# Expert weights laid out by feature and split on GpSimd during the second attention, with the router in steps of 512 rows ahead of the expert jobs

### Which function is being tuned?

```python
# masked attention, 16 heads of 16 features
scores = jnp.einsum('bhqd,bhkd->bhqk', Qh, Kh) * SCALE
scores = jnp.where(mask == 0, jnp.float32(1e-20), scores)
A = jax.nn.softmax(scores, axis=-1)
out = jnp.einsum('bhqk,bhkd->bhqd', A, Vh)
...
# experts
scores = jax.nn.softmax(x_flat @ gate_w.T, axis=-1)
_, topk_ids = jax.lax.top_k(scores, 2)
w = scores * in_topk
g, u = (gu[..., :I], gu[..., I:])              # I = 352
h = jax.nn.silu(g) * u
expert_out = jnp.einsum('nei,ehi->neh', h, experts_down)
out = jnp.einsum('neh,ne->nh', expert_out, w)
shared = jax.nn.silu(x_flat @ shared_gate_w.T) * (x_flat @ shared_up_w.T) @ shared_down_w.T
out = out + jax.nn.sigmoid(x_flat @ shared_expert_gate_w.T) * shared
```

### What was edited?

The host lays the expert weights out by feature (10 experts, the shared one counted as two, 2,176 columns each), so that no transposes are needed. During the second attention SyncE loads them in eight groups, and GpSimd scales each group and splits it into the two parts, in four pieces of three operations, one operation a round. To make room, DVE writes the masked scores straight into the tiles of the weights, where ACT takes the exponential in place, and the negated maxima have four buffers. The router's eight steps of 512 rows stand alone ahead of the jobs. The sums that give the places follow job 1, all 64 scatters stand in one row behind them, and two of the second half's shared jobs are moved ahead of the routed ones. The low parts of the hidden values go from GpSimd to DVE, the high parts of the tokens from GpSimd to ACT. The tiles for the job results and the gathered rows lie in the router's. Runs of removed lines are shown as "...".

```diff
+        def expert_weights(stack):
+            n = NX * XW
+            XG, XC = B // 2, NX * XW // (B // 2) // 4
+            xw_loaded, xw_split, xw_up, wr_loaded = sem("xw_loaded"), sem("xw_split"), sem("xw_up"), sem("wr_loaded")
+            t = {"xw": [sb(f"xw{i}", [P, n], F16, stack=stack) for i in (HI, LO)],
+                 "wr": sb("router_w", [P, KT, 9], stack=stack)}
...
+            def load(sp, g):
+                sp.dma_start(t["xw_raw"][:, :], a["experts_t"][:, bass.ds(g * (n // XG), n // XG)]).then_inc(xw_loaded, 16)
+            def sync(sp, it):
+                sp.wait_ge(xw_split, 12 * (it + 1))
+                load(sp, it + 1)
+            def set_up(pool):
+                nc.gpsimd.memset(t["xw_up"][:, :], W_UP).then_inc(xw_up, 1)
+                pool.wait_ge(xw_up, 1)
+            def split(pool, it, n_):
+                i = n_ % 16
+                if i >= 12:
+                    return
+                g, j = it + n_ // 16, i // 3
+                raw = t["xw_raw"][:, j * XC:(j + 1) * XC]
+                hi, lo = (w[:, bass.ds(g * (n // XG) + j * XC, XC)] for w in t["xw"])
+                if i % 3 == 0:
+                    pool.wait_ge(xw_loaded, 16 * g + 16)
+                    nc.gpsimd.tensor_tensor(raw, raw, t["xw_up"][:, :].broadcast_to((P, XC)), ALU.mult).then_inc(xw_split, 1)
+                elif i % 3 == 1:
+                    wait_apart(pool, xw_split, 12 * g + i)
+                    nc.gpsimd.tensor_copy(hi, raw).then_inc(xw_split, 1)
+                else:
+                    pool.wait_ge(xw_split, 12 * g + i)
+                    nc.gpsimd.tensor_tensor(lo, raw, hi, ALU.subtract).then_inc(xw_split, 1)
...
+                xw_load(sp, 0)
+                xw_load_router(sp)
...
-                rounds(pool, [(1, low_v), (1, widen), (4, low_heads)])
+                rounds(pool, [(1, low_v), (1, widen), (4, low_heads), (2, lambda it, n: xw_split(pool, it, n))])
...
+                        ins = nc.scalar.activation(t["w"][n % NW][:, g, :], t["w"][n % NW][:, g, :], ACT.Exp,
+                                                   bias=t["negmax"][:, n % NW, g:g + 1],
...
                 def maxima(it, n):
-                    if n >= 2:
-                        dve.wait_ge(exp_done, it * NB2 + n - 1)
                     wait_apart(dve, s_ps, it * NB2 + n + 3)
                     for g in range(GC):
-                        part = (slice(None), g // 2, slice((g % 2) * S, (g % 2 + 1) * S))
                         ins = nc.vector.tensor_tensor_reduce(
-                            t["ms"][n % 2][part], psum[:, (n % 2) * 2 + g // 2, (g % 2) * S:(g % 2 + 1) * S],
+                            t["w"][n % NW][:, g, :], psum[:, (n % 2) * 2 + g // 2, (g % 2) * S:(g % 2 + 1) * S],
                             t["keep"][:, g % 2, :], 1.0, LOWEST, ALU.mult, ALU.max,
                             accum_out=t["max"][:, n % 2, g:g + 1])
                     ins.then_inc(masked, 1)
                     dve.wait_ge(masked, it * NB2 + n + 1)
-                    nc.vector.tensor_scalar(t["negmax"][:, n % 2, :], t["max"][:, n % 2, :], -1.0, None, ALU.mult
+                    nc.vector.tensor_tensor(t["negmax"][:, n % NW, :], t["none"][:, :], t["max"][:, n % 2, :], ALU.subtract
...
+            UP, DOWN = KT * FI, 2 * KT * FI
+            MID = 2
+            jobs = [("shared", 0, c) for c in range(CH)] + [("shared", 1, c) for c in range(MID)] + \
+                   [("routed", 0, j) for j in range(NJ)] + [("shared", 1, c) for c in range(MID, CH)]
+            first_routed, first_tail = CH + MID, CH + MID + NJ
...
+                t["y"] = [x[:, 0, :].rearrange("p (a d) -> p a d", a=2) for x in t["xs"]]
+                t["yg"] = [x[:, :, :].rearrange("p (i k) d -> p i k d", i=2) for x in t["xn"]]
...
+                    if n < CH:
+                        sp.wait_ge(xn_split, n // 2 + 1)
...
-                sp.wait_ge(xn_split, 2 * NS)
-                sp.wait_ge(experts_set, 1)
+                sp.wait_ge(xn_split, 1)
...
+                    pool.wait_ge(x_hi, s + 1)
                     hi, lo = (t["x"][:, s * TS:(s + 1) * TS, i * D:(i + 1) * D] for i in (HI, LO))
...
+                    nc.gpsimd.tensor_tensor(lo, t["xn"][s % 2][:, :, :], hi, ALU.subtract).then_inc(xn_split, 1)
...
+                for t_ in range(NT):
+                    scatter(t_)
+                for i in range(2):
+                    pool.wait_ge(y_stored[i], 16 * ((NJ + 1 - i) // 2))
+                for c in range(CH):
                     gather(c)
...
             def tensor(pe, t):
...
+                def transposes(s):
+                    pe.wait_ge(xn_ready, s + 1)
+                    for kt in range(KT):
+                        for j in range(TS):
+                            ins = nc.tensor.transpose(psum[:, 2 * (s % 2) + kt, j * P:(j + 1) * P],
+                                                      t["xn"][s % 2][:, j, kt * P:(kt + 1) * P], ident[:, :])
+                    ins.then_inc(xt_ps, 1)
+                transposes(0)
+                transposes(1)
+                for s in range(NS):
+                    pe.wait_ge(xt_sb, s + 1)
+                    if s >= 2:
+                        pe.wait_ge(l_sb, s - 1)
+                    for j in range(TS):
                         for kt in range(KT):
...
+                            ins = nc.tensor.matmul(psum[:, 4 + s % 2, j * 16:j * 16 + NE + 1],
+                                                   t["xs"][s % 2][:, kt, j * P:(j + 1) * P],
+                                                   t["wr"][:, kt, :], start=(kt == 0), stop=(kt == KT - 1))
+                    ins.then_inc(l_ps, 1)
+                    if s + 2 < NS:
+                        transposes(s + 2)
...
-                        for dst, w in ((g[f], "wg"), (u[f], "wu")):
+                        for dst, w in ((g[f], 0), (u[f], UP)):
                             for kt in range(KT):
                                 for k, (pw, px) in enumerate(SPLIT):
-                                    ins = nc.tensor.matmul(dst[0:m], t[w][pw][:, bass.ds(e * GATE + kt * FI + lo, m)],
+                                    ins = nc.tensor.matmul(dst[0:m], t["xw"][pw][:, bass.ds(e * XW + w + kt * FI + lo, m)],
...
+                    if n == 1:
+                        places()
+                    if n == first_routed:
+                        pe.wait_ge(experts_set, 1)
...
+                def exps(s):
+                    act.wait_ge(step, 10 * s + 2)
+                    ex = t["ex"][:, s * TS:(s + 1) * TS, :]
+                    nc.scalar.activation(ex, ex, ACT.Exp).then_inc(exp_done, 1)
+                for s in range(NS):
+                    act.wait_ge(xt_ps, s + 1)
+                    if s >= 2:
+                        act.wait_ge(l_ps, s - 1)
+                    nc.scalar.copy(t["xs"][s % 2][:, :, :], psum[:, 2 * (s % 2):2 * (s % 2) + 2, :]).then_inc(xt_sb, 1)
+                    nc.scalar.copy(t["x"][:, s * TS:(s + 1) * TS, 0:D], t["xn"][s % 2][:, :, :]).then_inc(x_hi, 1)
+                    if s >= 1:
+                        exps(s - 1)
+                exps(NS - 1)
...
+                def shifted(s):
+                    rows = slice(s * TS, (s + 1) * TS)
+                    dve.wait_ge(l_ps, s + 1)
+                    nc.vector.tensor_copy(t["lg"][:, rows, :],
+                                          psum[:, 4 + s % 2, 0:64].rearrange("p (j n) -> p j n", j=TS)[:, :, 0:NE + 1]
+                                          ).then_inc(l_sb, 1)
+                    dve.wait_ge(l_sb, s + 1)
+                    small(nc.vector.tensor_reduce(t["mx"][:, rows], t["lg"][:, rows, 0:NE], X, ALU.max))
+                    small(nc.vector.tensor_tensor(t["ex"][:, rows, :], t["lg"][:, rows, 0:NE],
+                                                  t["mx"][:, rows].unsqueeze(2).broadcast_to((P, TS, NE)), ALU.subtract))
+                def ranked(s):
+                    rows = slice(s * TS, (s + 1) * TS)
+                    ex = t["ex"][:, rows, :]
+                    dve.wait_ge(exp_done, s + 1)
+                    small(nc.vector.tensor_reduce(t["sum"][:, rows], ex, X, ALU.add))
+                    small(nc.vector.reciprocal(t["mx"][:, rows], t["sum"][:, rows]))
+                    small(nc.vector.tensor_tensor(ex, ex, t["mx"][:, rows].unsqueeze(2).broadcast_to((P, TS, NE)), ALU.mult))
+                    of_j, of_i = ex.unsqueeze(2).broadcast_to(pair), ex.unsqueeze(3).broadcast_to(pair)
+                    small(nc.vector.tensor_tensor(t["gt"][:, :, :, :], of_j, of_i, ALU.is_gt))
+                    small(nc.vector.tensor_tensor(t["eq"][:, :, :, :], of_j, of_i, ALU.is_equal))
+                    small(nc.vector.tensor_tensor(eq, eq, tri, ALU.mult))
+                    small(nc.vector.tensor_tensor(t["gt"][:, :, :, :], t["gt"][:, :, :, :], t["eq"][:, :, :, :], ALU.add))
+                    small(nc.vector.tensor_reduce(t["rank"][:, rows, :], t["gt"][:, :, :, :], X, ALU.add))
```

(155 more changed lines are left out.)

173 lines of the change are left out of this document (17 added, 156 removed).

### What does the profiler show before the change?

The page is one execution under the profiler, slowest core; times in us unless marked ns, Lnnn a source line. Parts: engine busy times, 40 slices in busy tenths (PEclk is TensorE's granted clock), DMA queues, the critical chain, the costliest instruction groups (busy, mean ns, idle before and its releaser), DMA issues.

```text
span 2580.3 us, 75399 instructions
## 1 busy us (share of the span) xinstructions
PE 1966.8 (76%) x28615; PEld 1521.0 (59%) x28615; DVE 1639.2 (64%) x3935; ACT 1327.1 (51%) x3412; POOL 809.7 (31%) x651
## 2 busy tenths in 40 slices
PE   2264789888988956866775758788785849899995
PEld 1133678777877844322264435555553847799984
DVE  6165678777877847486776559989897442233344
ACT  2264456555655633485642459999994312233331
POOL 2001445444534550054700001111111328433367
PEclk9686899999999977988987979999998679999998
DMA  3343222222222114000002452322321324244455
GB/s 117 107 123 100 73 48 46 46 47 49 45 47 47 32 29 149 0 0 0 0 0 61 154 106 34 44 37 33 48 33 51 118 51 119 76 91 91 91 109 153
DMA packets 357182, 168.31 MB, mean 65 GB/s; under 512 B 198199, under 2 KB 352065, under 8 KB 356929
## 3 DMA queue, kind: packets, MB, share of 16 engines
q1 hardware_dynamic: 349004, 147.54, 25.2%
q0 software_dynamic: 6144, 16.79, 2.3%
q10 hardware_dynamic: 1780, 0.17, 0.1%
HBM read 82.82 MB, written 62.46 MB: 56 GB/s over the span
## 4 chain that ended last, share of the span: by engine, by line
PE 41%; issue 15%; POOL 13%; DVE 13%; ACT 11%; DMA 3%; SPq 3%; DVEq 1%; POOLq 1%; ACTq 0%
PE psum L2035 7%; PE psum L784 5%; PE psum L768 5%; ACT weights L1190 4%; PE psum L796 3%; PE psum L2047 3%; PE psum L273 3%; PE psum L1425 3%; PE psum L1481 3%; POOL xs_dr L1929 2%; PE psum L826 2%; POOL job_yg L1938 2%; POOL fw_raw L1404 2%; POOL xh L1946 2%; POOL gated L1396 2%
## 5 line engine op out<-in xcount | busy, mean ns | idle before, releaser
L719 POOL TENSOR_TENSOR weights<-weights,recip 128x1024 f32<-128x1024 f32 x128 | 242.7, 1896 | 357.5 <-DVE recip L908 357.5
L872 ACT ACTIVATE weights_t<-psum 128x512 f16<-128x512 f32 x256 | 139.8, 595 | 277.0 <-PE psum L796 277.0
L1190 ACT ACTIVATE weights<-masked_scores,negmax 128x256 f32<-128x256 f32 x512 | 253.8, 505 | 22.9 <-DVE negmax L1237 22.9
L862 ACT ACTIVATE weights<-psum,negmax 128x256 f32<-128x256 f32 x512 | 236.6, 487 | 26.3 <-DVE negmax L902 26.3
L902 DVE TENSOR_REDUCE negmax<-psum 128x4 f32<-128x1024 f32 x128 | 156.5, 1223 | 124.8 <-PE psum L784 124.8
L1121 PE MATMUL psum<-ident,weights 128*128 128x128 f32 x1024 | 158.7, 289 | 56.6 <-DVE weights_t L1249 55.3
L768 PE MATMUL psum<-k_pairs,q_blocks 96*32 96x256 f16 x4096 | 153.9, 292 | 56.7 <-issue 44.0
L1231 DVE CUSTOM_DVE_ANT_0 masked_scores<-psum,mask_kept 128x256 f32<-128x256 f32 x512 | 185.4, 418 | 11.5 <-PE psum L1111 10.7
L1425 PE MATMUL psum<-xq_t,wu_t 128*128 x576 | 141.9, 403 | 64.2 <-DVE amax_new L1681 48.3
L2035 PE MATMUL psum<-job_xt,xwg 128*128 128x256 f16 (+1 forms) x1278 | 177.0, 275 | 18.0 <-DMA job_xt<-x_parts 10.0
L1946 POOL TENSOR_TENSOR xh<-xh,xh 128x512 f16<-128x512 f32 (+1 forms) x142 | 128.6, 915 | 187.8 <-ACT xh L2092 186.6
(11 more groups left out here) (293 smaller groups left out, 4334.5 us busy)
## 6 DMA issues: line engine op xcount, KB each, us to landing
xs_dr<-zeros SPq DMA_DIRECT2D x6, 1664.0 KB, 14.7
y_dr<-job_y SPq DMA_DIRECT2D x39, 256.0 KB, 2.5
cin<-in_ctx SPq DMA_DIRECT2D x18, 512.0 KB, 4.0
q_dr<-q_part SPq DMA_DIRECT2D x64, 128.0 KB, 1.9
v_dr<-vo SPq DMA_DIRECT2D x16, 512.0 KB, 2.9
k_dr<-k_part SPq DMA_DIRECT2D x64, 128.0 KB, 1.9
v_b<-v_dr SPq DMA_DIRECT2D x32, 256.0 KB, 3.2
q_blocks<-q_dr SPq DMA_DIRECT2D x96, 64.0 KB, 2.3
```

Source lines behind the costliest of these rows:

```text
L719: nc.gpsimd.tensor_tensor(t["w"][n % NW][:, :, :], t["w"][n % NW][:, :, :], t["recip"][:, n % 2, :].unsqueeze(2).broadcast_to((P, GC, S)), ...
L862: ins = nc.scalar.activation(t["w"][n % NW][:, g, :], psum[:, (n % 2) * 2 + g // 2, (g % 2) * S:(g % 2 + 1) * S], ACT.Exp, bias=t["negmax" ...
L1190: ins = nc.scalar.activation(t["w"][n % NW][:, g, :], src, ACT.Exp, bias=t["negmax"][:, n % 2, g:g + 1], accum_out=t["sums"][bb][:, g, col ...
```

### What were the times without the change?

| | |
|---|---|
| median of 3 runs | 2576.81 us (2576.5 to 2580.59) |
| profiled execution | 2582.1 us, span 2580.3 us |
| PE busy | 1966.8 us, 76% |
| DVE busy | 1639.2 us, 64% |
| ACT busy | 1327.1 us, 51% |
| GpSimd (POOL) busy | 809.7 us, 31% |
| the chain that ended last | PE 41%, issue 15%, POOL 13%, DVE 13%, ACT 11% |

### Faster or slower?

The kernel now needs 2.7% less time.

| | before | after |
|---|---|---|
| median of 4 runs each | 2576.65 us (2575.52 to 2580.59) | 2506.65 us (2504.25 to 2509.03) |
| ratio | | 0.9726, 95% interval 0.9709 to 0.9743 |
| span of the profiled execution | 2580.3 us | 2502.5 us |

The kernel is 70.0 us faster, and the prediction had 68 us and 2509 us. The two spans differ by more, 77.8 us.

A forecast was written before the change was run, and what follows sets the result against it. It took PE's 5.90 us to pace the jobs: first job near 2057 us, routed jobs near 2168, 39 jobs to 2398, 14 tail jobs to 2482, end 2512 instead of 2580, 68 less. It predicted 2509 us, 2490 to 2532.

The forecast's parts named there:

- The split of the weights is free in the second attention: Second attention: 96 GpSimd operations, about 105 us, fit beside busy PE, DVE and ACT; nothing counted for that stage.
- the forecast's rival: Second attention: GpSimd's 105 us slow DVE by a sixth of each round, 75 us, giving 2583 us; chance of slower 0.03.
- The forecast's 105 us: Second attention: GpSimd time for 96 operations on 680 columns, at the subtraction's rate of 920 ns for 512.
- The first job comes 46 us earlier: Start of the expert jobs: first job near 2057 us instead of 2104, with only eight router steps left ahead.
- The router step: Ahead of the jobs: 3.21 + 1.80 us of PE plus about 2.4 us waiting for DVE; about 57 us with the start.
- The jobs go at PE's 5.90 us, also beside the scatters: Expert jobs: PE sets 5.90 us a job, since DVE takes the subtractions and is busy only 31 of 109 us there.
- 6.8 us a shared job: Shared jobs before: four GpSimd scatters of about 1.24 us and two subtractions of about 0.9 us on each job's path.
- The scatters end about when PE has done 18 shared jobs: Before the routed jobs: 18 shared jobs, places and slow start take about 111 us, about as long as 64 scatters.
- The end comes 30 us after the last job: Kernel's end: gathers wait for combines, one a job, so the last four follow the last job; end at 2512 us.

### Why was the prediction right, and where its terms were off?

The change saves 70 us for two causes: less work lies between the attention and the first expert job, which came 49.7 us sooner behind the statistics, and GpSimd no longer subtracts the low parts of the hidden values between its scatters and gathers, so that the 71 jobs took 425.6 us in place of 458.4, 32.8 less. Against these stand 8.0 us more between the last matmul and the end, and about 1.4 us in the attention.

The first cause is more than the weights. From the statistics' aggregation to the first expert matmul it took 112.3 us before and 62.6 after. Up to PE's last operation ahead of that matmul (the last transposes of weights before, the last router matmuls after) it took 78.6 us before and 61.2 after. From there to the matmul it took 33.6 us before and 1.4 after. PE's timeline shows the waits in it (start, us, what; in brackets: idle before, and what ended it), two lines before and one after:

```profile
2089.63 3.69 PE L2011 MATMUL psum<-router_two,ones_pp 128*128 128x256 f16 x32 [19.69 <-DVE router_two L2166]
2103.56 1.46 PE L2035 MATMUL psum<-job_xt,xwg 128*128 128x256 f16 x6 [10.01 <-DMA job_xt<-x_parts]
...
2050.58 6.20 PE L2027 MATMUL psum<-job_xt,xw 128*128 128x256 f16 x36 [1.35 <-DVE router_lg_ L2119]
```

Before, PE stood idle for 19.7 us: for the first 4.8 ACT and DVE finished the last weights, and then DVE ranked the experts of all tokens. It stood idle for another 10.0 us for the places and the first job's rows. After, the ranking runs inside the router's steps and the places follow job 1. So about two thirds of the 49.7 us, 32.3, were saved in this last part, and most of that was not the making of weights. No run does one of these things alone, so what the weights' layout and what the router's new order are worth was not isolated.

The second cause is shown from both sides. With the subtractions alone put back on GpSimd, between the scatters and gathers, the jobs took 458.6 us and the kernel 0.9861 of the time before; with the subtractions alone moved to DVE in the kernel before they took 423.1 us and the kernel 0.9842, where the whole change has 0.9726. In the kernel before PE waited 0.7 us for the subtraction in nearly every job beside the scatters, and then for the rows of the last scatter ahead of the first routed job:

```profile
2120.37 2.15 PE L2047 MATMUL psum<-xwd,xh 128*128 128x256 f16 x18 [0.68 <-POOL xh L1946]
...
2218.44 1.46 PE L2035 MATMUL psum<-job_xt,xwg 128*128 128x256 f16 x6 [7.96 <-DMA job_xt<-xs_dr]
```

That wait was 7.8 us with the subtractions put back and was gone with them moved in the kernel before. The kernel with the subtractions put back kept a gain of 36 us, about the first cause less its longer end (28.5 us behind the last matmul, 10.2 more than before). The two gains of 1.4 and 1.6% add to 3.0%, and the change has 2.7%: the parts are nearly separate.

Point by point:

- *The split of the weights is free in the second attention, since DVE and ACT set the rounds.* Right to a few us: the stretch grew from 462.0 to 463.4 us while GpSimd's busy time tripled, the masked maximum took 417 ns and the evacuation 684 ns a piece on DVE as before (418 and 685), and doing each operation of the split twice lengthened the stage by another 1.9 us and left the ratio at 0.9728. So the forecast's rival, by which GpSimd's work slows DVE by a sixth of each round and costs 75 us, was wrong by a wide margin. The forecast's 105 us for the 96 operations on 680 columns do not follow from its rate of 920 ns for 512 columns, which gives 117, and that rate is a mean over operations on 512 and on 256 columns; the operations took 113 us.
- *The first job comes 46 us earlier.* It came 53.0 us earlier in the span, 49.7 counted from the statistics. The router step was sized well (7.4 us forecast, 7.68 measured, with about 2.5 us in which PE waits for DVE); eight such steps are 59 us, where the forecast wrote 57 with the start, and they took 58.1. The origin was off: the forecast let the router begin at 2000 us, where the statistics before had ended at about 1994. Its picture of the time before, about 100 us of weights with the router between them, was in part wrong too: the last 33.6 us were mostly waits for the ranking, the places and a load.
- *The jobs go at PE's 5.90 us, also beside the scatters.* Right: 425 us forecast from the first job to PE's end, 425.6 measured. DVE's subtraction took 546 ns a piece, GpSimd's 920. The forecast priced GpSimd's part before at 6.8 us a shared job and left out the 8.0 us ahead of the routed jobs, which went with it.
- *The scatters end about when PE has done 18 shared jobs.* Right, and close: PE came to the first routed job at 2159.7 us without a wait, and with no shared job moved ahead it waited 11.2 us there.
- *The end comes 30 us after the last job, 12 us more than before.* It came 26.3 us after the last matmul, 8.0 more than before. The mechanism held: four sets of four gathers, 1.25 us a gather, ran behind the last matmul; but the first of them began at 2475.9 us, as PE ended, and not some us later.

Two terms were off by about 4 us each, the start and the end, both towards too small a gain; the range of 2490 to 2532 us had room for them. In the two traces the parts that the change touches gained 73.5 us, 5.5 more than forecast. That the medians came within 2 us of the forecast 68 is in part luck: the two profiled executions lay on opposite sides of their medians.

Moving two shared jobs ahead of the routed ones moved the wait and did not take it away: without it the ratio was 0.9735, with 11.2 us of waiting for scattered rows in the middle and 10.2 us less at the end. That the 0.9726 is better by 0.1% can't be told from these runs.

### What carries over to other kernels?

An engine that is 12% busy in one stage, as GpSimd was in the attention before, can still set the pace of another: look, job by job, at which engine's queue has no idle time ahead of the operation that the next engine waits for (0.3 us in 32 subtractions with these back on GpSimd), and move that operation to an engine with slack in that stage. Work that is ready early, such as weights, belongs into a stage whose limits are other engines, and one run with that work doubled shows what more of it costs there. Ahead of a stage, read what its engine waited for at the end: here 29.7 of the 112.3 us were idle time of PE, most of it for the router's ranking, the places and a load and not for weights. Reordering jobs to fill a wait is worth its gain less what the emptied end of the program then takes: price the end too.

### What did the runs show of the hardware?

Two things had not been expected.

A DVE subtraction with two inputs in SBUF was held here until the running GpSimd subtraction ended. The timeline of the kernel after (start, us, what) has a DVE subtraction on 32 columns beside GpSimd's on 1024 columns, and at the last step without it:

```profile
1996.51 4.21 POOL L1946 TENSOR_TENSOR x_parts<-xxn,x_parts 128x1024 f16<-128x1024 f32 x2 [18.09 <-ACT x_parts L2069]
1998.82 1.95 DVE L2124 TENSOR_TENSOR router_ex_<-router_lg_,router_mx_ 128x32 f32<-128x32 f32 x1
...
2006.27 2.12 POOL L1946 TENSOR_TENSOR x_parts<-xxn,x_parts 128x1024 f16<-128x1024 f32 x1 [5.55 <-ACT x_parts L2069]
2007.90 0.53 DVE L2124 TENSOR_TENSOR router_ex_<-router_lg_,router_mx_ 128x32 f32<-128x32 f32 x1
...
2050.69 0.19 DVE L2124 TENSOR_TENSOR router_ex_<-router_lg_,router_mx_ 128x32 f32<-128x32 f32 x1
```

GpSimd's operations end at 2000.72 and 2008.39 us, DVE's at 2000.77 and 2008.43; alone it takes 0.19 us. That is 1.76 us once and some 0.34 us in each of the next six steps. In the attention the negated maximum, which the change gave two SBUF inputs, had a mean of 227 ns with a median of 164 and a longest of 1106, where the kernel before, with one input, had 170; DVE's operations that read one operand from PSUM kept their times (417 ns against 418, 684 against 685). How much of the 1.4 us in the attention this makes was not isolated. The Trainium skill, SBUF — State Buffer, section "Who interferes with whom", says that a DVE instruction with two SBUF inputs contends with a GpSimd instruction that reads SBUF, and that one with at most one such input outside its two-port modes does not. The trace agrees on both.

A wait of PE cost more than its own length. With no shared job moved ahead of the routed ones, PE waited 11.2 us for the scattered rows. The stretches about that wait (bounds and length in us; PE, PEld, DVE, ACT and POOL busy with instructions; granted clock, DMA share, GB/s):

```profile
2130.00:2149.00 19.00, 19.00 (x175) 17.19 (x172) 9.39 (x20) 6.47 (x15) 14.43 (x16) 1.00 0.37 115
2149.00:2160.20 11.20, 0.07 (x1) 0.00 (x0) 1.26 (x4) 0.00 (x0) 4.80 (x5) 0.61 0.38 105
2160.20:2163.20 3.00, 2.94 (x14) 2.11 (x15) 0.00 (x0) 0.00 (x0) 0.00 (x0) 0.50 0.58 117
...
2166.70:2172.00 5.30, 5.30 (x51) 4.82 (x50) 2.23 (x7) 1.90 (x4) 0.00 (x0) 1.00 0.25 49
```

The granted clock is full (1.00, 2.4 GHz) ahead of the wait and half (0.50, 1.2 GHz) for the first 3 us behind it, and the first 36 matmuls take 6.41 us in place of the 3.93 of a dense job: 2.5 us on top of the 11.2. After the change the first job behind the router's stretch (granted clock 0.53) pays the like, 6.20 us.
